# A vision-transformer layer on one core: contexts and maximum placed before the second norm, and value products in passes of 384 columns

**Trace summary.** One profiled execution on the slowest core, in us unless ns is written; L12 is line 12 of the kernel. 1 busy time (PEld: TensorE's weight loads), 2 busy tenths in 40 slices (PEclk: granted clock), 3 DMA queues, 4 the chain that ended last, 5 costly groups with the idle time before them and its releaser, 6 DMA issues.

```text
span 210.0 us, 6000 instructions
## 1 busy us (share of the span) xinstructions
PE 199.8 (95%) x2453; PEld 182.0 (87%) x2453; DVE 134.0 (64%) x390; ACT 103.2 (49%) x246; POOL 30.1 (14%) x36
## 2 busy tenths in 40 slices
PE   7999899999979999999999999999999898999995
PEld 3777899887769999999999999999998787879894
DVE  1001774989789688858885888598946747566201
ACT  0202042744538924892489238933892585353430
POOL 8100239130031010301030103000301000111000
PEclk9999999999999999999999999999999999999999
DMA  6999874133742712701230123012301131010101
GB/s 166 339 386 265 255 204 132 30 42 59 148 188 49 156 63 52 171 10 39 50 31 0 41 45 34 5 37 47 31 3 41 36 31 11 3 42 0 39 0 56
DMA packets 35195, 17.53 MB, mean 83 GB/s; under 512 B 27488, under 2 KB 32480, under 8 KB 35168
## 3 DMA queue, kind: packets, MB, share of 16 engines
q1 hardware_dynamic: 33840, 15.56, 28.8%
q10 hardware_dynamic: 1328, 1.60, 2.7%
HBM read 13.88 MB, written 3.27 MB: 82 GB/s over the span
## 4 chain that ended last, share of the span: by engine, by line
PE 77%; DVE 10%; ACT 4%; POOL 3%; issue 3%; DMA 2%; ACTq 0%; SPq 0%; DVEq 0%
PE d L300 33%; PE mid L300 25%; PE a_ps L300 7%; PE a_ps L424 3%; PE v L300 3%; PE a_ps L401 2%; POOL win_s L1184 2%; DMA pinv_s<-pinvt 2%; PE v L351 2%; DVE st L891 1%; PE v L352 1%; DVE wt_s L933 1%; POOL rstd L1161 1%; DVE ssub L917 1%; DVE xT L908 1%
## 5 line engine op out<-in xcount | busy, mean ns | idle before, releaser
L1161 POOL TENSOR_TENSOR rstd<-ve,mhalf 128x2 f32<-128x2 f32 (+1 forms) x18 | 12.4, 690 | 159.8 <-DVE ve L895 159.8
L300 PE MATMUL d<-xT,win_s 128*128 128x256 f32 (+1 forms) x210 | 28.1, 287 | 1.1 <-DVE xT L909 0.7
L300 PEld LDWEIGHTS d<-xT,win_s 128*128 128x128 f32 x210 | 25.8, 188 | 2.7 <-DVE xT L909 1.2
L680 ACT ACTIVATE pexp<-ssub 128x272 f32<-128x272 f32 x16 | 6.9, 429 | 34.7 <-DVE ssub L917 34.6
L764 ACT ACTIVATE gl<-d,bin_s 128x256 f32<-128x256 f32 (+1 forms) x42 | 16.8, 484 | 6.1 <-PE d L300 6.1
L300 PE MATMUL d<-w_s,gl 128*128 128x192 f32 x108 | 19.3, 327 | 0.0
L300 PEld LDWEIGHTS d<-w_s,gl 128*128 128x128 f32 x108 | 17.7, 190 | 0.1
L914 DVE TENSOR_REDUCE smax<-mid 128x24 f32<-128x408 f32 x16 | 9.2, 574 | 12.6 <-PE mid L300 12.6
L687 ACT ACTIVATE pT<-a_ps 102x512 f32<-102x512 f32 x15 | 8.9, 597 | 12.8 <-PE a_ps L401 12.8
L300 PE MATMUL mid<-w_s,gl 128*128 128x192 f32 x84 | 14.9, 327 | 0.0
L300 PE MATMUL a_ps<-vbd,pT 102*32 102x96 f32 x480 | 13.0, 249 | 1.4 <-ACT pT L687 1.0
(11 more groups left out here) (136 smaller groups left out, 431.6 us busy)
## 6 DMA issues: line engine op xcount, KB each, us to landing
x_s<-xt SPq DMA_DIRECT2D x7, 768.0 KB, 5.8
wt_s<-wt SPq DMA_DIRECT2D x8, 288.0 KB, 4.8
v_dram<-wt_s SPq DMA_DIRECT2D x16, 96.0 KB
vbd<-v_dram SPq DMA_DIRECT2D x48, 32.0 KB, 2.4
out_p<-wt_s SPq DMA_DIRECT2D x8, 192.0 KB, 1.9
pinv_s<-pinvt SPq DMA_DIRECT2D x8, 128.0 KB, 4.9
x_s<-xt ACTq DMA_DIRECT2D x1, 768.0 KB, 7.5
w_s<-w ACTq DMA_DIRECT2D x1, 576.0 KB, 4.3
```

The lines of the kernel that those rows point to most:

```text
L300: return pe.matmul(out, lhsT, rhs, start=start, stop=stop)
L680: act.activation(pexp[:].rearrange("p t (c k) -> p c t k", c=HSETS)[:, 0:2], ssub[:, 1:5, :].rearrange("p (c t) k -> p c t k", c=2), ACT.E ...
L1161: pool.tensor_tensor(rstd[:, ln, at:at + n], ve[:, ln, at:at + n], mhalf[:, 0:n], ALU.pow).then_inc(pool_rstd, 1)
```

**Old kernel.**

| what | value |
|---|---|
| median of three runs | 211.89 us (211.46 to 211.99) |
| profiled execution, its own time | 211.82 us |
| its span in the profile | 210.0 us |
| TensorE matmul busy | 199.8 us, 95% |
| VectorE busy | 134.0 us, 64% |
| ScalarE busy | 103.2 us, 49% |
| GpSimd busy | 30.1 us, 14% |
| granted TensorE clock, mean | 1.00 |
| chain of waits that ended last | TensorE 77%, VectorE 10%, ScalarE 4% |
| VectorE bias add of the values (L959) of group 5 | 0.56 us |

**Reference program.**

```python
w = einsum('po,eco->ecp', pinv, proj_weight)           # 1024 -> 256 pixels
h = einsum('bcipjq,ecpq->bije', patches, w) + proj_bias
h = concatenate([cls_tok, h], axis=1)                  # 17 tokens
q, k, v = split(layernorm(h) @ w_qkv + b_qkv)          # 12 heads of 16
ctx = softmax(q @ k.T / 4) @ v
h = h + ctx @ w_out + b_out
h = h + gelu(layernorm(h) @ in_weight.T + in_bias) @ out_weight
```

**Patch.**

- The memory bank `v1` becomes the fourth bank of `mid`, beside the one that held the early values.
- In the loop bodies 1, 6 and 7, VectorE's `context` of the first step (and in 1 and 6 also `softmax_top` of the second) moves ahead of `normalise` of the second norm. In body 7 `finished` of the second tile and `context` of the second step move up as well.
- In body 7, TensorE does the first third of the second tile's last feed-forward product before the attention products of the first step.
- In body 6, ScalarE copies the probabilities of the second step before the last projections, not after them.
- The values of groups 3 to 6 (`v_early`) are made by `project_v_split`: high and low weights side by side as 384 columns, two such products and one of 192 for a tile, one bank for each tile. VectorE then adds the two halves and the bias in two instructions instead of one.
- Of the six DMA transfers that place the class token's values, two are issued after the stores of group 0's values.

```diff
--- before.py
+++ after.py
@@ -132,10 +132,10 @@
         first_s = sb("first_s", [P, 1])
 
 
-        mid = ctx.enter_context(nc.psum_tensor("mid", [P, 3, 512], F32))
+        mid = ctx.enter_context(nc.psum_tensor("mid", [P, 4, 512], F32))
         d_ps = [pb("d0"), pb("d1"), mid[:, 0], pb("d3")]
         s_ps, a_ps = mid[:, 1], pb("a_ps")
-        v_ps = [mid[:, 2], pb("v1")]
+        v_ps = [mid[:, 2], mid[:, 3]]
         rest_ps = [d_ps[1], s_ps, a_ps, v_ps[0], d_ps[0], d_ps[2]]
         last_ps = [v_ps[1], d_ps[1], d_ps[3]]
         fold_ps = [s_ps, a_ps, v_ps[0], v_ps[1]]
@@ -248,12 +248,20 @@
             load_spread((2, 3))
             load_x(2)
 
+            def place_cls(heads):
+                for h in heads:
+                    sp.dma_start(vbd[h * NT + NP:h * NT + NT, :, :, :, h * DK:(h + 1) * DK].rearrange(
+                        "p r b f d -> p (r b f) d"), vcls_dram.rearrange(
+                            "i (f d) -> (i f) d", f=2)[:, h * DK:(h + 1) * DK].unsqueeze(0)).then_inc(vcls_in, 16)
+
             def place_v(g):
                 sp.wait_ge(dve_val, g + 1)
                 by_token = v_dram[g].rearrange("(t b) e -> t b e", t=NP)
                 for t in range(TILES):
                     sp.dma_start(by_token[:, t * SB:(t + 1) * SB].rearrange("t b e -> b t e"), v_tok[:, t]
                                  ).then_inc(v_stored, 16)
+                if g == 0:
+                    place_cls(range(4, HH))
                 if g >= 2:
                     sp.wait_ge(pe_pv, STEPS * (g - 1))
                 sp.wait_ge(v_stored, 16 * TILES * (g + 1))
@@ -272,11 +280,7 @@
             sp.dma_start(vcls_dram, vcls[:]).then_inc(vcls_stored, 16)
             sp.wait_ge(pool_zero, 1)
             sp.wait_ge(vcls_stored, 16)
-            for h in range(HH):
-
-                sp.dma_start(vbd[h * NT + NP:h * NT + NT, :, :, :, h * DK:(h + 1) * DK].rearrange(
-                    "p r b f d -> p (r b f) d"), vcls_dram.rearrange(
-                        "i (f d) -> (i f) d", f=2)[:, h * DK:(h + 1) * DK].unsqueeze(0)).then_inc(vcls_in, 16)
+            place_cls(range(4))
             place_v(0)
             for i in range(G + 2):
                 if i >= 2:
@@ -361,6 +365,14 @@
                 mm(out, xb, wqkv_s[:, 1, cols], False, False)
                 mm(out, xb, wqkv_s[:, 3, cols], False, False)
                 return mm(out, la, wqkv_s[:, 0, cols], False, True)
+
+            def project_v_split(bank, t):
+
+                cols, tok = slice(2 * E, 3 * E), slice(t * P, (t + 1) * P)
+                both = bank[:, 0:2 * E].rearrange("p (r e) -> p r e", r=2)
+                mm(both, xT1[:, 0, tok], wqkv_s[:, 0:4:2, cols], True, False)
+                mm(bank[:, 0:E], xT1[:, 2, tok], wqkv_s[:, 0, cols], False, False)
+                return mm(both, xT1[:, 1, tok], wqkv_s[:, 1:4:2, cols], False, True)
 
             def project(g, blks):
                 n = GT + (CW if g == 0 else 0)
@@ -483,7 +495,7 @@
                     project(p, ((1, 0) if p else (0,), (2,) if p else (2, 1))[f]).then_inc(pe_qk, 1)
                 else:
                     for t in range(TILES):
-                        last = project_v(qkv_bank(p, f), t, t * E)
+                        last = project_v_split(v_ps[t], t) if v_early(p) else project_v(qkv_bank(p, f), t, t * E)
                     last.then_inc(pe_v, 1)
 
             def embed_group(a, t):
@@ -511,6 +523,8 @@
             def turn_second(d):
                 pe.wait_ge(dve_xn2, d + 1)
                 pe.wait_ge(dve_lo, min(d + 3, G))
+                if v_early(d + 2):
+                    pe.wait_ge(dve_val, d + 3)
                 turn(v_ps[1], xn2, 0, 0)
                 turn(v_ps[1], xn2, 1, 1).then_inc(pe_t2, 1)
 
@@ -578,6 +592,8 @@
                 out_proj(d_ps[1], cT[:, d % 2], 1)
                 if i >= 2:
                     p_transposes(s0)
+                if i == G - 1:
+                    ffn2(d_ps[3], 1, [(3 * (i - 2) + 1, (0, 1))], False)
                 if v_early(p):
                     project_group(p, 2)
                 if emb and i >= 2:
@@ -591,7 +607,7 @@
                 elif i == G - 2:
                     project_group(p, 2)
                 elif i == G - 1:
-                    second_ffn(i - 2, 1)
+                    ffn2(d_ps[3], 1, [(3 * (i - 2) + f + 1, (2 * f, 2 * f + 1)) for f in (1, 2)])
                 if i == 1:
                     project_group(p, 2)
                 c_transposes(s0)
@@ -849,10 +865,8 @@
                 high_2(d)
                 if emb and i >= 2:
                     qk_out(p, 1)
-                if i == G - 2:
-                    qk_out(p, 0)
                 p_out(s1)
-                if emb:
+                if prj:
                     qk_out(p, 0)
                 if d == 0:
                     act.wait_ge(late_in, 16 * 3)
@@ -956,8 +970,13 @@
                 dve.wait_ge(pe_v, g + 2)
                 if g >= 1:
                     dve.wait_ge(v_stored, 16 * TILES * g)
-                dve.tensor_tensor(v_tok, qkv_bank(g, 2)[:, 0:TILES * E].rearrange("p (t e) -> p t e", e=E),
-                                  bv_s.unsqueeze(1).to_broadcast([P, TILES, E]), ALU.add).then_inc(dve_val, 1)
+                bias = bv_s.unsqueeze(1).to_broadcast([P, TILES, E])
+                if v_early(g):
+                    link(dve.tensor_tensor(v_tok, mid[:, 2:4, 0:E], bias, ALU.add))
+                    dve.tensor_tensor(v_tok, mid[:, 2:4, E:2 * E], v_tok, ALU.add).then_inc(dve_val, 1)
+                else:
+                    dve.tensor_tensor(v_tok, qkv_bank(g, 2)[:, 0:TILES * E].rearrange("p (t e) -> p t e", e=E),
+                                      bias, ALU.add).then_inc(dve_val, 1)
 
             dve.memset(cT[:, 0].rearrange("p h t -> p (h t)"), 0.0).then_inc(dve_init, 1)
             dve.memset(mhalf[:], -0.5)
@@ -1089,16 +1108,21 @@
                 stats(lambda t: h2[:, d % 2, t, :], 1, TILES)
                 if v_early(p):
                     values(p)
+                if i in (1, G - 2, G - 1):
+                    context(s0, summed)
+                if i in (1, G - 2):
+                    softmax_top(s1)
                 if d >= 1:
                     dve.wait_ge(pe_t2, d)
                 normalise(lambda t: h2[:, d % 2, t, :], xn2, 1, TILES, ("ln2", d)).then_inc(dve_xn2, 1)
                 if emb and i >= 2:
                     embedded(a, 0)
-                context(s0, summed)
-                if i in (1, G - 1):
+                if emb and i >= 2:
+                    context(s0, summed)
+                if emb and i >= 2 or i == G - 1:
                     softmax_top(s1)
-                if i not in (1, G - 1):
-                    softmax_top(s1)
+                if i == G - 1:
+                    finished(i - 2, 1)
                 if emb:
                     if i >= 2:
                         embedded(a, 1)
@@ -1114,13 +1138,13 @@
                 if prj:
                     masks(p)
                 if i == G - 1:
-                    finished(i - 2, 1)
-
+                    context(s1, summed)
                     dve.wait_ge(pe_o, TILES * i + 1)
                     dve.wait_ge(pool_hb, i + 1)
                     link(dve.tensor_tensor(h2[:, i % 2, 0, :], d_ps[0][:, 0:E], hb_s[:, i % 4, 0, :], ALU.add))
                     stats(lambda t: h2[:, i % 2, 0, :], 1, 1, at=2)
-                context(s1, summed)
+                else:
+                    context(s1, summed)
                 if prj:
                     masks_z(p)
                 if i == 1:
```

**Estimate beforehand.** The prediction took TensorE to bound the kernel. Its terms, 1.2 + 0.6 + 1.1 + 0.8 + 0.2 = 3.9 us, took 211.9 to 208.0 us, range 206.8 to 209.5 us.

**After the run.** Run time went down by 1.7%.

The changed kernel took 208.14 us (median of four, 207.91 to 208.72) beside 211.68 us (210.96 to 211.99) for the kernel before on the same chip: a ratio of 0.9834, 95% interval 0.9813 to 0.9855, or 3.5 us less. The profiled execution took 208.72 us, the slowest of the four, with a span of 206.9 us.

A forecast was written before the change was run, and what follows sets the result against it.

The forecast's parts named there:

- five terms: Predicted savings: 1.2 us in group 1, 0.6 in group 6, 1.1 in group 7, 0.8 from value passes, 0.2 from class values.
- TensorE bounds the middle, and the last groups and group 1 hold holes: TensorE busy throughout 69.40 to 154.70 us; groups 1, 6 and 7 leave it idle 2.05, 1.01 and 1.52 us.
- Group 1 gives 1.2 us, as a wait of 1.12 us goes: Group 1, second step: context and maximum fill VectorE's idle time, ending the probabilities' 1.12 us wait; 1.2 us back.
- Group 6 gives 0.6 us: Group 6: the same order, with probabilities copied ahead of the projections, gives 0.6 of 1.01 us.
- Group 7 gives 1.1 us: Group 7: two chunks fill a hole, context and maximum come sooner, output add stops holding feed-forward; 1.1 of 1.52 us.
- Passes of 384 columns save 0.25 us in each of four groups, and a possible hole of 0.1 us in each takes 0.2 us back in all: Groups 3 to 6, values: wider passes save 1.0 us; VectorE's extra add may open holes, so 0.8 us is counted.
- Two class transfers placed later give 0.2 us: Before the first attention product: later class values bring the first values sooner and close about 0.2 us.
- The way to the slow side: Middle groups: extra add delays norm and maximum by 0.6 us, group 7's holes move down; 212.7 us; chance of slower 0.03.

**Why the prediction was right.**

The forecast was 208.0 us (206.8 to 209.5) from a sum of 3.9 us, and 208.14 us was measured beside 211.68 us. The main cause of the gain is that idle time of TensorE in groups 1, 6 and 7 was closed by the new order of the other engines' work: VectorE does the contexts, and in groups 1 and 6 the maximum too, while it waits for the root of the second norm, and ScalarE copies the probabilities earlier in group 6. Without the new value passes the kernel still took 208.83 us beside 211.76 us. The value passes alone brought it from 211.76 to 210.81 us. Between the scores of group 1's second step and the last twelve products the kernel before took 147.76 us, and a second profile of the changed kernel 143.90 us; the parts are 1.26 us in group 1, 0.77 in groups 2 to 5, 0.86 in group 6 and 0.97 in group 7, together 3.86 us. In the first profile of the changed kernel the same stretch took 144.46 us, 3.30 us less than before.

That the median came within 0.14 us of the forecast is partly luck: the same kernel measured again took 206.84 us, and of the five terms one came to nothing, one was too small, and others were right in size with a step wrong in them.

- **TensorE bounds the middle, and the last groups and group 1 hold holes.** Right. In groups 2 to 5 TensorE is busy for the whole stretch before (85.30 of 85.30 us) and after (84.52 of 84.52 us). Where it is full only less work helps, where it has holes only an earlier release.
- **Group 1 gives 1.2 us, as a wait of 1.12 us goes.** The mechanism is right, and the size is in part luck. TensorE waited 1.12 us for ScalarE's copy, which waited for VectorE's maximum; the body shrank from 11.09 to 9.83 us. With VectorE's order of group 1 undone the 1.12 us wait and the 11.14 us came back. Two terms that the forecast did not have nearly cancel: the context transposes started 0.36 us sooner (2.23 to 1.87 us after the scores), and the transposes of the second norm, which VectorE now makes later, started 0.26 us later behind them (0.48 to 0.74 us). The first profile of the changed kernel shows a gain of only 0.71 us, as TensorE's weight loads stood still for 0.41 us in the middle of 32 attention products, which cost 0.55 us in all. Four other traces with the new order of group 1 lack this break.
- **Group 6 gives 0.6 us.** Too small: 0.86 us. All three waits of TensorE there went (idle time 1.01 to 0.23 us). ScalarE's copy of the probabilities started at 168.33 us, 0.64 us ahead of the attention products that waited for it, and now starts at 165.49 us, 1.32 us ahead of them. The forecast named both moves, VectorE's and ScalarE's, but did not say what each wait would give; no run separates the two, so their shares are not shown. Here too the transposes of the second norm start later behind the context transposes, 0.73 us instead of 0.44 us.
- **Group 7 gives 1.1 us.** About right in size, 0.97 us, but made up otherwise. The step that two chunks of a feed-forward product (its first third) fill a hole of 0.69 us is true of that hole only: without them the hole was 0.69 us and the next wait 0.20 us, with them 0.00 and 0.63 us. They were worth 0.21 us. The other 0.76 us is there without them, so it comes from VectorE's new order in that group. Contexts and maximum were to come about 0.5 us sooner; the contexts came 1.13 us sooner and the maximum, still behind the norm there, 0.32 us. The late output add no longer holds the first feed-forward product, which had waited 0.41 us for it, as forecast.
- **Passes of 384 columns save 0.25 us in each of four groups, and a possible hole of 0.1 us in each takes 0.2 us back in all.** Right in the sum, 0.8 us against 0.74 to 0.78 us, but by luck in its last step. No hole opened: the stretch is full. What is missing is on TensorE itself: the values got 0.25 us shorter (1.12 to 0.87 us) and the embedding behind them 0.06 us longer. The working has a slip too: at 0.118 us for a product of 192 columns and 0.18 us for one of 384, two and four of them take 0.96 us and not 0.92, a saving of 0.22 us; and holes of 0.1 us would be 0.4 us in four groups, of which half was taken off without a reason. VectorE's second add took 0.56 us and used up its wait of 0.42 us for the root; the norm started 0.97 us after the end of the statistics instead of 0.89 us, 0.08 us later rather than 0.2.
- **Two class transfers placed later give 0.2 us.** Missed. From the first scores to the second step of group 1 the changed kernel took 16.42 us in one profile and 16.01 us in the other, the kernel before 16.44 us, and the kernel before with only the new passes, where these transfers stand as before, 16.02 us. The difference is one between executions, and nothing of it can be put down to the transfers. In the first profile with the new place the last of the six transfers into the value layout was issued at 47.3 us, as before: they started 0.57 us sooner but took 4.61 us to issue instead of 3.99 us.
- **The way to the slow side** (the extra add delays the norm by its full length, holes only move down) came true in a small part: the hole of group 7 did move down, 0.43 us of 0.69 us. The add delayed the norm by 0.08 us only, since the norm had a wait ahead of it.

On the pace of the passes the Trainium skill, page "TensorE: Matmul & The Clock Gate", section "LDWEIGHTS (loading the stationary operand)", says that a weight load takes its number of columns divided by 1.2 in ns, whatever the rows. By that rule 128 columns take an estimated 107 ns, and the trace is near it: six weight loads of the embedding's low part came every 0.12 us (0.74 us for six), ten of the values before every 0.11 us. Products of 256 columns on such weights came at nearly the same pace, one every 0.12 us (30 from 64.58 to 68.19 us before), and those of 384 every 0.16 us (five loads in 0.81 us before). So up to 256 columns the columns did not set the pace; that the weight load did is the reading by that rule. Two products of 192 on the same weights, 0.22 us, cost more than one of 384. Merging two products that share a weight tile saves one weight load.

**What to carry to other kernels.**

Where an engine is idle because it waits for a short round trip through another engine (here the root on GpSimd, 0.7 us), put the work that feeds the critical engine into that gap, and look for what else stands behind it in the same queue: here the norm came later, and its transposes started 0.26 us later than they had. Before a hole is counted as gained, follow the next wait behind it: if that one hangs on another engine's chain, filling the hole only moves it, as 0.43 of 0.69 us here. On a full TensorE look for products with the same stationary tile and few columns, and join them.

**What the runs showed of the hardware that was not expected.**

- TensorE stood still for 0.41 us within 32 products that have no wait among them, in one profile of the changed kernel and in none of four others with the same order there. The profile lists transfers of instructions on a queue of their own (19 transfers, 0.31 MB). The Trainium skill, page "Runtime: NRT & Kernel Launch", section "Instruction fetch mechanics", says that each engine's sequencer fetches its instructions by DMA in blocks of 16 KiB; the 0.31 MB in 19 transfers agree with the size. That the break was such a transfer, late behind 768 KB pixel loads, is not shown: it was absent with the pixel loads moved, but also in three traces with both of them in place. One thing speaks for it. The transfer of instructions nearest ahead of the products landed 3.2 us after the scores of group 1's second step in the broken trace, and 0.3 to 2.5 us after them in the four others. One thing speaks against it: it had landed 1.8 us before the break began at 62.84 us. This stays open.
- The same kernel, measured in two sessions, gave 208.14 and 206.84 us, each with runs within 0.8 us of one another, while the kernel before stayed at 211.68 and 211.78 us. Whether both were on one chip is not known; but within the second session, on one chip, the changed kernel without the early chunks in group 7 had a median 1.07 us higher, and in the profiles 0.99 us lay ahead of any code that differs. In the two profiles of the changed kernel 1.25 of the 1.8 us between them lies ahead of the scores of group 1's second step, and 0.55 us in the broken products. The 1.25 us fall in three places: 0.44 us ahead of the first embedding product, 0.40 us from there to the first scores, and 0.41 us from those on.
- The first embedding products started between 21.90 and 23.44 us in kernels whose code up to there is the same but for a bank. Most of that comes from a change of pace of TensorE in its first ten microseconds. The products that fold the patch weights (288 columns) start at half their later pace, one every 0.48 us instead of every 0.24 us, and how long that lasts differs between executions. The repeat of the changed kernel, then the one with group 1's order undone:

```profile
6.57 1.68 PE L304 MATMUL mid<-wt_s,pinv_s 128*128 128x288 f32 x6
8.09 0.65 PE L304 MATMUL a_ps<-wt_s,pinv_s 128*128 128x288 f32 x2
```

```profile
6.60 3.08 PE L304 MATMUL mid<-wt_s,pinv_s 128*128 128x288 f32 x6
9.48 0.80 PE L304 MATMUL a_ps<-wt_s,pinv_s 128*128 128x288 f32 x2
```

  The same six products took 1.52 us in one and 2.88 us in the other, 1.36 of the 1.54 us between their embedding starts. The granted clock reads 1.00 in both from 6.6 to 9.4 us, so that row does not show what changed; what ended the slow pace stays open. Half a microsecond between two of these kernels is therefore read from stretches between equal instructions, not from medians.
